# Channel-major decay sums, the product with Wo in three fp32r products, and a reordered start of the tile in a gated linear attention kernel

## The chip, the cores and the metric

The kernel runs on one core of a Trainium2 chip. A core has five engines that run their own programs and meet at semaphores: TensorE (PE in the rows) for matrix products, VectorE (DVE), ScalarE (ACT), GpSimd (POOL) and SyncE (SP), which issues most of the DMAs. Products land in PSUM, in eight banks; everything else lies in SBUF. The metric is the device time of one execution in microseconds (us); lower is better.

## The reference

The input is x of 8 x 1024 tokens with 512 channels. The first layer normalizes x, multiplies by W_in and adds a depooled context (an exponentially decayed running sum over patches). The second layer is what the change touches: gated linear attention with a dense branch (q1, k1) and a branch of four experts (q2, k2), where every channel has its own log decay at every token. Cut to its core:

```python
def chunk_gla(q, k, v, gk, C=64):
    g = jnp.cumsum(gc, axis=1)                  # log decays summed within a chunk
    g_last = g[:, -1]
    qg = qc * jnp.exp(g)
    kg = kc * jnp.exp(-g)
    A = jnp.einsum('cthd,cshd->chts', qg, kg)
    A = A * jnp.tril(jnp.ones((C, C), q.dtype))
    o_intra = jnp.einsum('chts,cshe->cthe', A, vc)
    k_out = kc * jnp.exp(g_last[:, None] - g)
    chunk_kv = jnp.einsum('cthd,cthe->chde', k_out, vc)
    decay = jnp.exp(g_last)
    # scan over chunks: S = S * decay + chunk_kv; o_inter = qg @ S
...
gk1 = jax.nn.log_sigmoid(x @ Wg1a @ Wg1b + bg1) / 16      # and gk2 in the same way
k2 = jax.nn.softmax(x @ Wka @ Wkb, axis=-1)               # over the 64 channels of a head
o = o_dense + o_sparse.sum(axis=1)
o = o * lax.rsqrt(jnp.mean(o * o, axis=-1, keepdims=True) + EPS) * norm_w
o = o * (g * jax.nn.sigmoid(g))
return o @ Wo
```

There are 8 heads of 64 channels. The experts' decays count only where a token is routed to the expert (top 1 of 4), and q2 and k2 are scaled by the routing weight.

## The kernel before

The tokens are cut into 64 tiles of 128. Each engine has one hand-written program, and a call `step(i, u)` in each of them works on three tiles at a time: `a = i` in the first layer, `b = i - 1` in the projections and decays, `c = i - 2` in attention, state and output. Four steps are unrolled, the rest runs in a loop of two steps, and two more steps drain the pipe. An engine does its instructions strictly in the order written; `at(engine, s["x"], tile)` makes it wait until event x of that tile has happened. So the order of the code is the order of the work, and a wait holds up all that stands behind it on its engine.

What is to be known of the steps around the change:

- **Decay sums.** `gate_l` holds the log decays, 128 tokens x 2 x 512 channels. PE multiplies them by a triangular matrix (`cum_mat`, and `cum_mat2` masked to tokens of the same expert), lines 820 and 826, one product of 512 columns each. The sums come out with tokens in the rows. ACT makes exp(+g) and exp(-g) of each (`e1p`, `e1m`, `e2p`, `e2m`). The sums of whole chunks, channels in rows, are made apart, with sixteen small products of 2 or 8 columns (lines 867 and 869, eight pairs of a kind, written to `dec`).
- **Decayed q and k.** DVE multiplies q1 by e1p (line 1186) and q2 by e2p (line 1190); POOL multiplies k1 by e1m (448) and the softmax numerator of k2 by e2m (452); DVE scales the latter by the routing weight and the softmax's denominator (line 1231, `kt2`). PE then turns all four (`turn`, four 128 x 128 transposes, line 680), and ACT copies the results out of PSUM (lines 615 to 622).
- **Output.** DVE makes the variance `o_var` of o (1198), POOL its inverse root `o_rs` (441), DVE the normed `o_n` (1225). PE turns o_n, ACT copies it (`o_t`, 599), and PE multiplies by `wo_s` in four fp32 products, two at line 894, two at line 901. Between the two pairs PE turns `x1`, the first layer's result for tile a.
- **First layer's result.** DVE makes x1 (1243), its statistics (1246 to 1254), then `dec_first` (1258, a 128 x 20 product of the chunk decay with a mask), then `xn_lo` (1263), then the residual `x1_late` (1268). ACT makes `xn_hi` from the turned x1 (627). POOL makes the inverse root rs2 (461) as soon as DVE has the variance, and behind it the state times the decay (465, 128 x 1280).
- **Start of a step.** On PE: the experts' attention scores (line 707), then the low-rank product `low` of xn (lines 692 to 694), then the turn of the raw input `xs`, then the token count: two small bf16 products with `tri_bound` (773, 774), then the dense scores (707). `tri_bound` (1034) is the first DVE instruction of a step, so it stands right behind x1_late of the step before.

A product of "split" operands (`times`) is three fp32r products, hi x hi, hi x lo and lo x hi, in which x = x_hi + x_lo:

```python
mm(dst, x_hi[:, k, :], w_hi[:, k, :], start=(k == 0), stop=False)
mm(dst, x_hi[:, k, :], w_lo[:, k, :], start=False, stop=False)
return mm(dst, x_lo[:, k, :], w_hi[:, k, :], start=False, stop=(k == KC - 1))
```

The rows print one line for helpers, so tiles and their forms tell the groups apart. Names in rows are cut: `k` is k1 or k2, `q_t` any turned q, `pair_a`, `pair_o`, `pair_r` and `pair_z` are pairs of PSUM banks.

Of the kernel before, what the change touches and what calls it, by code (L numbers as in the profile page):

```python
# [46 lines left out]
def xattn_ffn(nc, x, ctx_in, lens, w_in, b_in, g_res, g_init, wq, wk, wv, wqa, wqb, wka, wkb,  # L47
# [14 lines left out]
    with stack:  # L62
        def sb(name, shape, dt=F32):
            return stack.enter_context(nc.sbuf_tensor(name, shape, dt))

# [100 lines left out]
        e1p = sb("e1p", [P, D])  # L166
        e1m = sb("e1m", [P, D])
        e2p = sb("e2p", [P, D])
        e2m = sb("e2m", [P, D])
# [1124 lines left out]
```

## Time and profile before

| | |
|---|---|
| time, median of 3 runs | 2476.96 us (2476.94 to 2478.38) |
| the profiled execution's own time | 2478.13 us |
| its span, first to last instruction | 2476.0 us |
| TensorE clock granted, mean | 0.990 of full speed |
| PE busy | 2398.0 us, 97% of the span |
| DVE busy | 1953.2 us, 79% |
| ACT busy | 1214.5 us, 49% |
| POOL busy | 1079.2 us, 44% |

A row of a timeline gives start and duration in us, engine, source line, operation, output <- inputs, and size; x4 means four instructions in a row drawn as one. A bracket at the end is the idle time of the engine just before, and what ended it. Matmuls overlap, so what a group of PE takes is read from its start to the start of the next, not from its duration. A tile's work repeats with a fixed period, so a time may be carried by one period to meet rows of the neighbouring step.

### The profile page before, as it was taken

The numbers are of one execution on the slowest core, as the hardware profiler recorded it, in microseconds if no ns is written. First come the engines' busy times: TensorE is split into PE (matmuls) and PEld (weight loads), VectorE is DVE, ScalarE is ACT, GpSimd is POOL, SyncE is SP. The second block draws the span as 40 slices with busy tenths as digits, with TensorE's granted clock in tenths as the row PEclk, the third lists the DMA queues.
The fourth block names the chain that finished last, engine by engine and source line by source line (L and its number), as shares of the span: only waits on it lengthen the run. The fifth ranks groups of instructions, "written<-read, shape, count | busy, mean of one in ns | idle before, by whom it ended". The sixth has DMA issues, their size and how long they took to land.

```text
span 2476.0 us, 47861 instructions
## 1 busy us (share of the span) xinstructions
PE 2398.0 (97%) x16047; PEld 1728.3 (70%) x16047; DVE 1953.2 (79%) x4332; ACT 1214.5 (49%) x2387; POOL 1079.2 (44%) x804
## 2 busy tenths in 40 slices
PE   3599999999999999999999999999999999999997
PEld 2377777777777777777777777777777777777775
DVE  6687787787787787787788788778778778778775
ACT  2254555555455455455455455455455545545542
POOL 1235435444444444444443543543544444444452
PEclk9799999999999999999999999999999999999998
DMA  4223223323323323322322322322322332332320
GB/s 130 26 38 44 26 38 42 25 38 42 30 35 42 32 33 41 42 23 40 42 24 39 42 25 39 42 25 38 42 25 38 42 28 36 42 31 34 41 17 9
DMA packets 44976, 91.09 MB, mean 37 GB/s; under 512 B 9044, under 2 KB 9140, under 8 KB 44952
## 3 DMA queue, kind: packets, MB, share of 16 engines
q1 hardware_dynamic: 39904, 89.20, 28.7%
q10 hardware_dynamic: 5048, 1.59, 0.3%
q8 instruction: 13, 0.21, 0.0%
q14 instruction: 11, 0.09, 0.0%
HBM read 57.22 MB, written 16.78 MB: 30 GB/s over the span
## 4 chain that ended last, share of the span: by engine, by line
PE 96%; DVE 3%; POOL 0%; ACT 0%; issue 0%; SPq 0%; DMA 0%; DVEq 0%; POOLq 0%
PE pair_r L692 11%; PE pair_r L694 10%; PE pair_r L693 10%; PE pair_a L707 6%; PE pair_o L713 5%; PE pair_a L850 5%; PE pair_o L894 5%; PE pair_o L901 4%; PE pair_o L720 3%; PE pair_z L820 3%; PE pair_z L826 3%; PE pair_a L728 3%; PE pair_o L867 2%; PE pair_r L728 2%; PE pair_a L680 2%; PE pair_o L869 2%
## 5 line engine op out<-in xcount | busy, mean ns | idle before, releaser
L439 POOL TENSOR_TENSOR o<-o,g_silu 128x512 f32<-128x512 f32 x64 | 101.4, 1584 | 770.7 <-ACT o_n L586 770.7
L416 POOL TENSOR_TENSOR rs_a<-var_a,minus_half 128x2 f32<-128x2 f32 x64 | 45.0, 704 | 457.4 <-DVE var_a L1075 457.4
L594 ACT ACTIVATE v_e<-pair_r,onehot_rs 128x512 f32<-128x512 f32 x256 | 155.0, 689 | 128.8 <-PE pair_a L850 128.8
L1231 DVE SCALAR_TENSOR_TENSOR kt<-e2m,fac,k_rec 128x512 f32<-128x512 f32 x64 | 109.1, 1705 | 74.4 <-POOL e2m L452 74.4
L707 PEld LDWEIGHTS pair_a<-q_t,k_t 64*128 64x128 f32 x2048 | 124.3, 187 | 53.4 <-issue 49.4
L707 PE MATMUL pair_a<-q_t,k_t 64*128 64x128 f32 x2048 | 148.7, 285 | 1.9 <-DVE pair_a L1038 1.4
L465 POOL TENSOR_TENSOR state<-state,dec 128x1280 f32<-128x1280 f32 x64 | 149.0, 2328 | 2.4 <-DVE state L1236 2.4
L421 POOL TENSOR_TENSOR state<-state,dec_first 128x1280 f32<-128x1280 f32 x64 | 149.4, 2334 | 0.3
L527 ACT CAST xhat_hi<-pair_o 128x512 fp32r<-128x512 f32 x64 | 37.4, 585 | 226.1 <-PE pair_o L680 226.1
L599 ACT COPY o_t<-pair_a 128x512 f32<-128x512 f32 x64 | 37.4, 585 | 224.2 <-PE pair_a L680 224.2
L1263 DVE TENSOR_TENSOR xn_lo<-pair_z,xn_hi 128x512 fp32r<-128x512 f32 x64 | 44.3, 692 | 125.0 <-ACT xn_hi L627 125.0
L713 PEld LDWEIGHTS pair_o<-v,att 128*128 128x128 f32 x1024 | 120.7, 194 | 25.2 <-issue 23.6
L713 PE MATMUL pair_o<-v,att 128*128 128x64 f32 x1024 | 129.6, 280 | 1.4 <-DVE att L1094 1.4
L850 PE MATMUL pair_a<-v_e,kt 128*64 128x256 f32 x1024 | 125.6, 388 | 3.3 <-DVE o L1182 3.3
L692 PE MATMUL pair_r<-wv_hi,xn_hi 128*128 128x512 f32 x256 | 126.7, 495 | 0.0
L1147 DVE SCALAR_TENSOR_TENSOR gate_l<-gate_l,pair_z 128x1024 f32<-128x1024 f32 x64 | 78.1, 1221 | 60.0 <-ACT gate_l L557 60.0
L850 PEld LDWEIGHTS pair_a<-v_e,kt 128*64 128x64 f32 x1024 | 68.1, 137 | 79.4 <-issue 47.9
L894 PE MATMUL pair_o<-wo_s,o_t 128*128 128x512 f32 x256 | 121.9, 599 | 0.7 <-ACT o_t L599 0.7
L901 PE MATMUL pair_o<-wo_s,o_t 128*128 128x512 f32 x256 | 120.4, 593 | 0.0
L452 POOL TENSOR_TENSOR e2m<-k_exp,e2m 128x512 f32<-128x512 f32 x64 | 111.7, 1745 | 0.0
L692 PE MATMUL pair_r<-wq_hi,xn_hi 128*128 128x512 f32 x256 | 111.4, 435 | 0.0
L692 PE MATMUL pair_r<-w_in_hi,xhat_hi 128*128 128x512 f32 x256 | 109.3, 427 | 0.0
(370 smaller groups left out, 7535.1 us busy)
## 6 DMA issues: line engine op xcount, KB each, us to landing
ctx<-in_ctx SPq DMA_DIRECT2D x64, 512.0 KB, 3.6
xs<-in_x SPq DMA_DIRECT2D x64, 256.0 KB, 3.7
depool_last<-depool SPq DMA_DIRECT2D x64, 256.0 KB, 11.1
out<-x_late SPq DMA_DIRECT2D x64, 256.0 KB, 2.0
ctx<-in_L_xattn_W_in SPq DMA_DIRECT2D x1, 1024.0 KB, 6.6
wo_s<-in_L_ffn_Wo SPq DMA_DIRECT2D x4, 256.0 KB, 9.2
q<-in_L_ffn_Wq SPq DMA_DIRECT2D x2, 256.0 KB, 10.6
b_in_s<-in_L_xattn_b_in ACTq DMA_DIRECT2D x1, 256.0 KB
```

What stands on the lines that cost most here:

```text
L421: g.tensor_tensor(state[:, :, :, :], state[:, :, :, :], dec_first[:, pc, :, :].unsqueeze(3).to_broadcast([P, PAIRS, SLOTS, DK]), ALU.mult) ...
L465: g.tensor_tensor(state[:, :, :, :], state[:, :, :, :], dec[:, pc, 1, :, :].unsqueeze(3).to_broadcast([P, PAIRS, SLOTS, DK]), ALU.mult).th ...
L594: last = sc.mul(v_e[:, e, :], bank[3][:, :], onehot_rs[:, e:e + 1])
L692: mm(dst, x_hi[:, k, :], w_hi[:, k, :], start=(k == 0), stop=False)
L693: mm(dst, x_hi[:, k, :], w_lo[:, k, :], start=False, stop=False)
L694: return mm(dst, x_lo[:, k, :], w_hi[:, k, :], start=False, stop=(k == KC - 1))
L707: last = mm(pair_a[:, j, pr * P:(pr + 1) * P], kt[rows(j), pr, :], qt[rows(j), pr, :], start=first and pr == 0, stop=not first, skip_group ...
L713: mm(pair_o[:, j, pr * DK:(pr + 1) * DK], att1[:, j, pr, :], v[:, pc, head_cols(pr, j)], start=(pr == 0), stop=False, skip_group_check=True)
L728: last = mm(pair[:, j, :].rearrange("p (e a d) -> p a e d", e=NE, a=2)[:, pr % 2], q2_t[rows(j), pr, :], state[rows(j), pr, 1:SLOTS, :], s ...
L850: last = mm(bank[bk][rows(j), which * NE * DK:(which + 1) * NE * DK], kt2[:, hd], v_e[:, :, hd], start=True, stop=True)
L894: mm(bank[2][:, :], o_t[:, k, :], wo_s[:, k, :], start=(k == 0), stop=False)
L901: last = mm(bank[2][:, :], o_t[:, k, :], wo_s[:, k, :], start=False, stop=(k == KC - 1))
```

## The change

The diff makes five changes, and moves instructions by writing them in another order.

1. Decay sums are made with channels in the rows: `gate_l` is now the stationary operand, in chunks of 128 channels, and `cum_mat1` / `cum_mat2` (widened by eight columns that give the chunk sums of the experts) move. Eight products of 128 or 136 columns, all ahead of the second routed product, take the place of the two of 512 and the sixteen small ones. The second routed product waits for ACT's exponentials of the first of them (gt3).
2. PE turns q1, k1, q2 and k2 before the decay. DVE multiplies each in PSUM by e1 or e2 (`decayed`, four times). ACT's four copies, DVE's two products and `kt2`, and POOL's two products go. DVE gets a tiny `k2_fac` (128 x 8), POOL one product k2_exp x k2_fac. The decayed keys are needed with tokens in the rows too, so PE turns k1 and k2_t once more, and ACT copies these 128 x 1024 values.
3. The product with Wo is made as `times` with `wo_hi`, `wo_lo` and a split o: ACT makes the high part, DVE the low one (`o_t_lo`, in the buffer of `xhat_lo`). Wo is scaled and split before the loop on POOL and ACT; DVE loses its scaling there.
4. x1 is turned behind the whole product with Wo; the turn of xs and the token count stand ahead of low.
5. On DVE, q1_t and k1_t stand between var2 and dec_first.

Core of the diff:

```diff
+    g.tensor_scalar(wo_rows[k], wo_rows[k], norm_col[:, 0:1], 0.0, ALU.mult, ALU.add).then_inc(s["wo_scaled"], 1)
+for k in range(KC):
+    pool.wait_ge(s["wo_rounded"], k + 1)
+    g.tensor_tensor(wo_lo[:, k, :], wo_rows[k], wo_hi[:, k, :].bitcast(F32), ALU.subtract).then_inc(s["wo_split"], 1)
...
-        at(pool, s["gt1_exped"], b)
-        at(pool, s["k1_copied"], b)
-        at(pool, s["kvd_made"], b - 2)
-        at(pool, s["k1_turned"], b - 1)
-        g.tensor_tensor(kt1[:, pb, :], k1[:, :], e1m[:, :], ALU.mult).then_inc(s["kt1_made"], 1)
-        at(pool, s["gt2_exped"], b)
-        at(pool, s["k2_exped"], b)
-        at(pool, s["kt2_made"], b - 1)
-        g.tensor_tensor(e2m[:, :], k2_exp[:, :], e2m[:, :], ALU.mult).then_inc(s["k2d_made"], 1)
+        at(pool, s["k2_faced"], b)
+        g.tensor_tensor(heads(k2_exp[:, :]), heads(k2_exp[:, :]), over_heads(k2_fac[:, :]),
+                        ALU.mult).then_inc(s["k2s_made"], 1)
...
+        sc.copy(e1[:, :, :, 63], triu[:, P - 1:P].unsqueeze(2).to_broadcast([P, 2, PAIRS])).then_inc(s["dec_exped"], 1)
...
+        sc.copy(o_t_hi[:, :, :], bank[6][:, :].rearrange("p (c t) -> p c t", c=KC)).then_inc(s["o_hi_made"], 1)
...
+        moved(pe, x_in, a, pa)
+        at(pe, s["dep_copied"], a - 1)
+        turn(4, xs[:, pa]).then_inc(s["xhat_turned"], 1)
+
+        at(pe, s["tri_made"], a)
+        mm(bank[3][:, 0:P], ones_b[:, :], tri_bound[:, :], start=True, stop=True)
+        mm(bank[3][:, P:P + 1], tri_bound[:, :], ones_b[:, 0:1], start=True, stop=True).then_inc(s["cum_made"], 1)
...
+        turn(0, k1)
+        turn(1, k2_t[:, :, :].rearrange("p a t -> p (a t)")).then_inc(s["kt_turned"], 1)
...
-        mm(bank[0][:, :], cum_mat[:, :], gate_l[:, 0, :], start=True, stop=True).then_inc(s["gt1_made"], 1)
+        at(pe, s["q2_copied"], b)
+        mm(bank[6][:, 0:P + 2 * NE], gate_l[:, 1, 3 * P:4 * P], cum_mat2[:, :], start=True, stop=True).then_inc(s["gt3_made"], 1)
+        for k in range(3):
+            last = mm(bank[1][:, k * (P + 2 * NE):(k + 1) * (P + 2 * NE)], gate_l[:, 1, k * P:(k + 1) * P],
+                      cum_mat2[:, :], start=True, stop=True)
+        last.then_inc(s["gt2_made"], 1)
+        for k in range(KC):
+            last = mm(bank[0][:, k * P:(k + 1) * P], gate_l[:, 0, k * P:(k + 1) * P], cum_mat1[:, :],
+                      start=True, stop=True)
+        last.then_inc(s["gt1_made"], 1)
     if live(c):
         at(pe, s["q2_copied"], c + 1)
         at(pe, s["k2_subbed"], c + 1)
+        at(pe, s["gt3_exped"], c + 1)
         routed(1, pair_a).then_inc(s["o_made"], 1)
     if live(b):
-        mm(bank[1][:, :], cum_mat2[:, :], gate_l[:, 1, :], start=True, stop=True).then_inc(s["gt2_made"], 1)
 
...
-            mm(bank[2][:, 2 * k:2 * k + 2], gate_l[:, 0, k * P:(k + 1) * P], half_z[:, :],
-               start=True, stop=True)
-            last = mm(bank[2][:, 8 + 8 * k:16 + 8 * k], gate_l[:, 1, k * P:(k + 1) * P],
-                      z2_half[:, :, :].rearrange("p j e -> p (j e)"), start=True, stop=True)
-        last.then_inc(s["dec_made"], 1)
...
-        at(pe, s["qt1_made"], b)
+        at(pe, s["kv1_added"], b - 1)
+        turn(5, q2).then_inc(s["q2_turned"], 1)
+        at(pe, s["k2s_made"], b)
+        at(pe, s["gt1_exped"], b)
+        turn(0, k2_exp).then_inc(s["k2_turned"], 1)
         at(pe, s["v_copied"], b)
-        turn(3, e1p).then_inc(s["q1_turned"], 1)
-        at(pe, s["kt1_made"], b)
+        turn(3, q1).then_inc(s["q1_turned"], 1)
         at(pe, s["state_added"], b - 1)
         at(pe, s["dep_copied"], b + 1)
-        turn(4, kt1[:, pb]).then_inc(s["k1_turned"], 1)
-        at(pe, s["qt2_made"], b)
-        at(pe, s["kv1_added"], b - 1)
-        turn(5, e2p).then_inc(s["q2_turned"], 1)
-        at(pe, s["kt2_made"], b)
-        at(pe, s["gt1_exped"], b)
-        turn(0, kt2).then_inc(s["k2_turned"], 1)
+        turn(4, k1).then_inc(s["k1_turned"], 1)
     if live(c):
         at(pe, s["o_t_made"], c)
-        at(pe, s["dec_exped"], c + 1)
-        for k in range(2):
-            mm(bank[2][:, :], o_t[:, k, :], wo_s[:, k, :], start=(k == 0), stop=False)
+        pe.wait_ge(s["wo_split"], KC)
+        for k in range(KC):
+            last = times(bank[2][:, :], o_t_hi, o_t_lo, wo_hi, wo_lo, k)
+        last.then_inc(s["y_made"], 1)
     if live(a):
         at(pe, s["x1_made"], a)
         at(pe, s["gt2_exped"], a - 1)
         turn(1, x1).then_inc(s["xn_turned"], 1)
-    if live(c):
-        for k in range(2, KC):
-            last = mm(bank[2][:, :], o_t[:, k, :], wo_s[:, k, :], start=False, stop=(k == KC - 1))
-        last.then_inc(s["y_made"], 1)
...
-dve.wait_ge(s["weights_in"], 16 * WEIGHTS)
-then(ve.tensor_scalar(wo_s[:, :, :], wo_s[:, :, :], norm_col[:, 0:1], None, ALU.mult))
...
-    if live(b):
-        at(dve, s["gt1_exped"], b)
-        at(dve, s["q1_copied"], b)
-        ve.tensor_tensor(e1p[:, :], q1[:, :], e1p[:, :], ALU.mult).then_inc(s["qt1_made"], 1)
-        at(dve, s["gt2_exped"], b)
-        at(dve, s["q2_copied"], b)
-        at(dve, s["q2_turned"], b - 1)
-        ve.tensor_tensor(e2p[:, :], q2[:, :], e2p[:, :], ALU.mult).then_inc(s["qt2_made"], 1)
...
+        ve.tensor_scalar(k2_fac[:, :], k2_rec[:, :], fac[:, 0:1], None, ALU.mult).then_inc(s["k2_faced"], 1)
...
-    if live(b):
-        at(dve, s["k2d_made"], b)
-        at(dve, s["k2_reced"], b)
-        at(dve, s["kv1_made"], b - 1)
-        ve.scalar_tensor_tensor(heads(kt2[:, :]), heads(e2m[:, :]), fac[:, 0:1], over_heads(k2_rec[:, :]),
-                                ALU.mult, ALU.mult).then_inc(s["kt2_made"], 1)
...
+        at(dve, s["o_hi_made"], c)
+        ve.tensor_tensor(o_t_lo[:, :, :], bank[6][:, :].rearrange("p (c t) -> p c t", c=KC),
+                         o_t_hi[:, :, :].bitcast(F32), ALU.subtract).then_inc(s["o_t_made"], 1)
+
+    def decayed(dst, bk, e, n, made):
+
+        return ve.tensor_tensor(dst, bank[bk][:, :].rearrange("p (a t) -> p a t", a=PAIRS), e[:, n, :, :],
+                                ALU.mult).then_inc(made, 1)
+
+    if live(b):
+        at(dve, s["q2_turned"], b)
+        at(dve, s["gt2_exped"], b)
+        at(dve, s["o_made"], b - 1)
+        decayed(q2_t[:, :, :], 5, e2, 0, s["q2_t_made"])
+        at(dve, s["k2_turned"], b)
+        at(dve, s["kt_turned"], b - 1)
+        decayed(k2_t[:, :, :], 0, e2, 1, s["k2_t_made"])
     if live(a):
...
+        at(dve, s["q1_turned"], b)
         at(dve, s["dec_exped"], b)
+        at(dve, s["o_base_made"], b - 1)
+        decayed(q1_t[:, :, :], 3, e1, 0, s["q1_t_made"])
+        at(dve, s["k1_turned"], b)
+        decayed(k1_t, 4, e1, 1, s["k1_t_made"])
         at(dve, s["state_first"], b - 2)
         ve.tensor_scalar(dec_first[:, pb, :, :], dec[:, pb, 0, :, :], keep[:, bass.ds(b, 1)], None,
                          ALU.mult).then_inc(s["dec_kept"], 1)
```

What stands on DVE at the end of a step and the beginning of the next, before (`resid` is the first layer's sum without the product, `stat2`, `mv2`, `var2` lead to its variance, `keep` is 0 at the start of a sequence):

```order
L1243 SCALAR_TENSOR_TENSOR x1<-pair_r,rs_a,resid 128x512 [waits x1_moved,xn_turned,resid_made,w_made]
L1246 BN_STATS stat2<-x1 128x6 [waits x1_made]
...
L1254 TENSOR_SCALAR var2<-mv2 128x1 [waits x1_rs,x1_mean]
L1258 TENSOR_SCALAR dec_first<-dec,keep 128x20 [waits state_first,dec_exped]
L1263 TENSOR_TENSOR xn_lo<-pair_z,xn_hi 128x512 [waits xn_hi_made]
L1268 TENSOR_TENSOR x1_late<-pair_o,x1_late 128x512 [waits x1_moved,y_made]
...
L1034 TENSOR_SCALAR tri_bound<-triu_b,bound 128x128
```

and after:

```order
L1251 SCALAR_TENSOR_TENSOR x1<-pair_r,rs_a,resid 128x512 [waits x1_moved,xn_turned,resid_made,w_made]
L1254 BN_STATS stat2<-x1 128x6 [waits x1_made]
...
L1262 TENSOR_SCALAR var2<-mv2 128x1 [waits x1_rs,x1_mean]
L1235 TENSOR_TENSOR q1_t<-pair_r,e1 128x512 [waits o_base_made,dec_exped,q1_turned]
L1235 TENSOR_TENSOR k1<-pair_o,e1 128x512 [waits k1_turned]
L1271 TENSOR_SCALAR dec_first<-dec,keep 128x20 [waits state_first]
L1276 TENSOR_TENSOR xn_lo<-pair_z,xn_hi 128x512 [waits xn_hi_made]
L1281 TENSOR_TENSOR x1_late<-pair_o,x1_late 128x512 [waits x1_moved,y_made]
...
L1038 TENSOR_SCALAR tri_bound<-triu_b,bound 128x128
```

A line of "..." stands for rows left out. Two products that read PSUM (q1_t and k1, which is k1_t's buffer) now stand between var2 and dec_first; xn_lo, x1_late and tri_bound still follow dec_first.

PE from the turn of o_n to the dense scores, before:

```order
L680 MATMUL pair_a<-ident,o_n 128x128 [waits kv0_added,o_n_made]
...
L680 MATMUL pair_r<-ident,e1p 128x128 [waits v_copied,qt1_made]
...
L680 MATMUL pair_o<-ident,kt1 128x128 [waits dep_copied,state_added,kt1_made]
...
L894 MATMUL pair_o<-wo_s,o_t 128x512 [waits dec_exped,o_t_made]
...
L680 MATMUL pair_z<-ident,x1 128x128 [waits gt2_exped,x1_made]
...
L901 MATMUL pair_o<-wo_s,o_t 128x512 x2
L707 MATMUL pair_a<-q2_t,k2_t 128x128 [waits o_t_made,k2_t_made,q2_t_made]
...
L692 MATMUL pair_o<-low_hi,xn_hi 128x260 [waits res_made,xn_lo_made]
...
L680 MATMUL pair_o<-ident,xs 128x128 [waits x_in1,dep_copied,k1_t_made,q1_t_made]
...
L773 MATMUL pair_r<-tri_bound,ones_b 128x128 [waits tri_made]
L774 MATMUL pair_r<-ones_b,tri_bound 128x1
L707 MATMUL pair_a<-q1_t,k1_t 128x128 [waits a2_masked]
```

and after:

```order
L687 MATMUL pair_a<-ident,o_n 128x128 [waits kv0_added,o_n_made]
...
L693 MATMUL pair_o<-wo_hi,xhat_hi 128x512 [waits wo_split,o_t_made]
...
L687 MATMUL pair_z<-ident,x1 128x128 [waits gt2_exped,x1_made]
...
L708 MATMUL pair_a<-q2_t,k2_t 128x128 [waits o_t_made,k2_t_made,q2_t_made]
...
L687 MATMUL pair_o<-ident,xs 128x128 [waits x_in1,dep_copied,k1_t_made,q1_t_made]
...
L767 MATMUL pair_r<-tri_bound,ones_b 128x128 [waits tri_made]
L768 MATMUL pair_r<-ones_b,tri_bound 128x1
L693 MATMUL pair_o<-low_hi,xn_hi 128x260 [waits res_made,xn_lo_made]
...
L687 MATMUL pair_z<-ident,k1 128x128 x4
L687 MATMUL pair_z<-ident,k2_t 128x128 x4
L708 MATMUL pair_a<-q1_t,k1 128x128 [waits a2_masked]
```

The turn of xs and the two products with tri_bound moved ahead of low, the second turns of the keys came in behind it, and Wo stands in one piece ahead of x1.

## Rows read from the trace of the kernel before

**Rows 1.** Page: busy share, granted clock by slices; then chain by engine.

```profile
PEclk9799999999999999999999999999999999999998
...
PE 96%; DVE 3%; POOL 0%; ACT 0%; issue 0%; SPq 0%; DMA 0%; DVEq 0%; POOLq 0%
```

**Rows 2.** Timeline of PE, one period, steps around 1003 to 1040.

```profile
1003.25 0.63 PE L680 MATMUL pair_a<-ident,o_n 128*128 128x128 f32 x4
...
1005.47 1.88 PE L894 MATMUL pair_o<-wo_s,o_t 128*128 128x512 f32 x4
1007.18 0.60 PE L680 MATMUL pair_z<-ident,x 128*128 128x128 f32 x4
...
1009.43 1.16 PE L707 MATMUL pair_a<-q_t,k_t 64*128 64x128 f32 x16
1010.52 0.39 PE L692 MATMUL pair_o<-low_hi,xn_hi 128*128 128x260 f32 x1
...
1012.07 0.60 PE L680 MATMUL pair_o<-ident,xs 128*128 128x128 f32 x4
1012.51 0.22 PE L773 MATMUL pair_r<-tri_bound,ones_b 128*128 128x128 bf16 x1
...
1018.20 0.50 PE L692 MATMUL pair_r<-wk_hi,xn_hi 128*128 128x512 f32 x1
...
1021.18 0.50 PE L736 MATMUL pair_a<-w_up_hi,up_hi 64*128 64x512 f32 x2
...
1025.97 1.12 PE L820 MATMUL pair_z<-gate_l,cum_mat 128*128 128x512 f32 x2
...
1038.26 0.38 PE L867 MATMUL pair_o<-half_z,gate_l 128*128 128x2 f32 x2
...
1040.07 0.63 PE L680 MATMUL pair_a<-ident,o_n 128*128 128x128 f32 x4
```

**Rows 3.** Timeline of DVE: output norm, x1 and the end of that step.

```profile
1032.89 0.53 DVE L1198 TENSOR_SCALAR o_var<-o_ss 128x8 f32<-128x8 f32 x1
...
1036.07 0.89 DVE L1225 TENSOR_TENSOR o_n<-o,o_rs 128x512 f32<-128x512 f32 x1
...
1041.10 0.75 DVE L1243 SCALAR_TENSOR_TENSOR x<-pair_r,rs_a,resid 128x512 f32<-128x512 f32 x1 [0.89 <-issue]
...
1042.83 0.15 DVE L1254 TENSOR_SCALAR var<-mv 128x1 f32<-128x1 f32 x1
1043.02 0.24 DVE L1258 TENSOR_SCALAR dec_first<-dec,keep 128x20 f32<-128x20 f32 x1
1045.26 0.69 DVE L1263 TENSOR_TENSOR xn_lo<-pair_z,xn_hi 128x512 fp32r<-128x512 f32 x1 [2.01 <-ACT xn_hi L627]
1046.36 0.69 DVE L1268 TENSOR_TENSOR x_late<-pair_o,x_late 128x512 f32<-128x512 f32 x1 [0.41 <-PE pair_o L901]
1046.97 0.24 DVE L1034 TENSOR_SCALAR tri_bound<-triu_b,bound 128x128 bf16<-128x128 bf16 x1
```

**Rows 4.** Timeline of POOL in the same step.

```profile
1031.80 1.59 POOL L439 TENSOR_TENSOR o<-o,g_silu 128x512 f32<-128x512 f32 x1 [11.79 <-ACT o_n L586]
1033.49 1.64 POOL L441 TENSOR_TENSOR o_rs<-o_var,minus_half 128x8 f32<-128x8 f32 x1
1035.11 1.30 POOL L448 TENSOR_TENSOR kt<-k,e1m 128x512 f32<-128x512 f32 x1
...
1043.06 0.61 POOL L461 TENSOR_TENSOR rs<-var,minus_half 128x1 f32<-128x1 f32 x1 [2.06 <-DVE var L1254]
1043.64 2.33 POOL L465 TENSOR_TENSOR state<-state,dec 128x1280 f32<-128x1280 f32 x1
```

**Rows 5.** Timeline of ACT in the same step.

```profile
1040.74 0.58 ACT L599 COPY o_t<-pair_a 128x512 f32<-128x512 f32 x1 [3.52 <-PE pair_a L680]
...
1044.64 0.59 ACT L627 CAST xn_hi<-pair_z 128x512 fp32r<-128x512 f32 x1 [1.14 <-PE pair_z L680]
```

**Rows 6.** Timeline of DVE in the prologue.

```profile
69.43 1.28 DVE L1007 TENSOR_SCALAR wo_s<-wo_s,norm_col 128x2048 f32<-128x2048 f32 x1
```

More of the change, by code:

```diff
@@ L165, in xattn_ffn @@
         k2_rec = sb("k2_rec", [P, H])
[L166 to L169, printed above, removed]
+        k2_fac = sb("k2_fac", [P, H])
+        e1, e2 = (sb(n, [P, 2, PAIRS, P]) for n in ("e1", "e2"))
         dec = sb("dec", [P, 2, 2, PAIRS, SLOTS])
         dec_first = sb("dec_first", [P, 2, PAIRS, SLOTS])
-        kt1 = sb("kt1", [P, 2, D])
-        kt2 = sb("kt2", [P, D])
+        kt = sb("kt", [P, 2, D])
         q1_t = sb("q1_t", [P, PAIRS, P])
-        k1_t = sb("k1_t", [P, PAIRS, P])
+        k1_t = k1[:, :].rearrange("p (a t) -> p a t", a=PAIRS)
         q2_t = sb("q2_t", [P, PAIRS, P])
@@ L193, in xattn_ffn @@
         w_z_rows = gate_l
-        scratch = [v[:, n, :].rearrange("p (c n) -> p c n", n=P) for n in range(2)] + [q2_t[:, :, :], kt2[:, :].rearrange("p (c n) -> p c n", n=P)]
+        scratch = [v[:, n, :].rearrange("p (c n) -> p c n", n=P) for n in range(2)] + [q2_t[:, :, :], k2_t[:, :, :]]
         lens_i = lens_rows[0:NCOL, :]
@@ new lines, in step @@
+                    for n in range(2):
+                        sc.activation(e2[:, n, 3, :], bank[6][:, 0:P], ACT.Exp, scale=1.0 - 2.0 * n)
+                    sc.activation(dv[:, 3, :, 1:SLOTS], bank[6][:, P:P + 2 * NE].rearrange("p (j e) -> p j e", j=2),
+                                  ACT.Exp).then_inc(s["gt3_exped"], 1)
+                    sums2 = bank[1][:, 0:3 * (P + 2 * NE)].rearrange("p (a n) -> p a n", a=3)
+                    at(act, s["gt2_made"], b)
+                    for n in range(2):
+                        sc.activation(e2[:, n, 0:3, :], sums2[:, :, 0:P], ACT.Exp, scale=1.0 - 2.0 * n)
@@ new lines, in step @@
+                    for j in range(2):
+                        last = sc.activation(dv[:, 0:3, j, 1:SLOTS], sums2[:, :, P + NE * j:P + NE * (j + 1)], ACT.Exp)
+                    last.then_inc(s["gt2_exped"], 1)
+                    at(act, s["gt1_made"], b)
+                    at(act, s["k1_t_made"], b - 1)
+                    for n in range(2):
+                        last = sc.activation(e1[:, n, :, :], bank[0][:, :].rearrange("p (a t) -> p a t", a=PAIRS), ACT.Exp,
+                                             scale=1.0 - 2.0 * n)
@@ L681, in turn @@
                 return last
-            def product(bk, lhs_t, w):
-                for k in range(KC):
-                    last = mm(bank[bk][:, :], lhs_t[:, k, :], w[:, k, :], start=(k == 0), stop=(k == KC - 1))
-                return last
             def times(dst, x_hi, x_lo, w_hi, w_lo, k):
@@ L756, in step @@
                     attention(k2_t, q2_t, True).then_inc(s["a2_made"], 1)
-                if live(b):
-                    at(pe, s["xn_lo_made"], b)
-                    at(pe, s["res_made"], b - 2)
-                    for k in range(KC):
-                        last = times(bank[2][:, 0:2 * P + NE], xn_hi, xn_lo, low_hi, low_lo, k)
-                    last.then_inc(s["low_made"], 1)
                 if live(c):
@@ L774, in step @@
                     mm(bank[3][:, P:P + 1], tri_bound[:, :], ones_b[:, 0:1], start=True, stop=True).then_inc(s["cum_made"], 1)
+                if live(b):
+                    at(pe, s["xn_lo_made"], b)
+                    at(pe, s["res_made"], b - 2)
+                    for k in range(KC):
+                        last = times(bank[2][:, 0:2 * P + NE], xn_hi, xn_lo, low_hi, low_lo, k)
+                    last.then_inc(s["low_made"], 1)
                 if live(c):
+                    turn(0, k1)
+                    turn(1, k2_t[:, :, :].rearrange("p a t -> p (a t)")).then_inc(s["kt_turned"], 1)
                     at(pe, s["a2_masked"], c)
@@ L849, in step @@
                                 hd = slice((2 * pr + j) * DK, (2 * pr + j + 1) * DK)
-                                last = mm(bank[bk][rows(j), which * NE * DK:(which + 1) * NE * DK], kt2[:, hd],
+                                last = mm(bank[bk][rows(j), which * NE * DK:(which + 1) * NE * DK], kt[:, 1, hd],
                                           v_e[:, :, hd], start=True, stop=True)
```

121 lines of the change are left out of this document (60 added, 61 removed).

## The prediction

> **What bounds the kernel now.** The page comes first: the chain of work that ended last is PE for 96% of the span, and the granted clock is nine tenths of full speed or more, so at or near the 2.4 GHz level, in all slices but the second and the last [rows 1]. Then the timeline of PE over one period: from the turn of o_n at 1003.25 to the next at 1040.07 is 36.82 us, and the groups follow each other with no idle bracket [rows 2]. So PE's work is the time, as long as nothing makes PE wait. Then DVE, POOL and ACT at the end of the step, to see what is late next [rows 3 to 5]. There the other engines have slack: tri_bound is written by 1047.21 [rows 3], and PE uses it at 1012.51 + 36.82 = 1049.33 [rows 2], 2.1 us later. That slack is what the change spends.
>
> **PE's work, part by part, per tile [rows 2].**
> - Product with Wo. Its two halves and the turn of x1 take 1005.47 to 1009.43 = 3.96; a turn takes 0.44 (xs, 1012.07 to 1012.51), so the four fp32 products cost 3.52. Twelve fp32r products of the same size (wk) take 1018.20 to 1021.18 = 2.98. Saving 0.54.
> - The sixteen small products run from 1038.26 to 1040.07. Saving 1.81.
> - Decay sums: two products of 512 columns at 1.12 become 1056 columns in eight pieces. By columns that adds 0.07; I take 0.1. Piecewise cost could show as a matmul that waits for its weights; that end is a rival below.
> - Two more turns: 2 x 0.44 = 0.88.
>
> Sum: -0.54 - 1.81 + 0.1 + 0.88 = -1.37 a tile. Of the 64 tiles' steps, less the fill of the pipe, 62 are full ones, so -85 us if PE never waits. The second routed product waits for gt3, but six more products of the sums, some 1.7 us, stand between; ACT's short exponentials fit, and I cost that wait at nothing. So too the wait of the score product on DVE's q2_t and k2_t: Wo's 2.98 covers it.
>
> **What the other engines do.** Call S the start of PE's turn of o_n, and carry the times of before over.
> - ACT starts its copy of o_t 0.67 after S (1040.74 against 1040.07) for 0.58 [rows 2, 5]. After the change that is o's high part, so DVE's o_t_lo runs S+1.28 to 1.88, then q2_t and k2_t. DVE's products of this size with one operand in PSUM step by 0.6: x1_late to tri_bound is 0.61 [rows 3]. So x1 starts at S+3.08; before it was S+1.03.
> - From x1's start to var2's end is 1042.98 - 1041.10 = 1.88 [rows 3]: S+4.96. Then q1_t at S+5.00, k1_t at S+5.60, and dec_first could start at S+6.20.
> - POOL starts rs2 0.08 after var2 ends and the state product 0.58 later, for 2.33 [rows 3, 4]: S+5.62 to S+7.95. **So dec_first now falls inside POOL's state product.** Before, it starts at 1043.02, ahead of both of them (1043.06 and 1043.64), and takes 0.24.
> - Behind dec_first on DVE's queue are xn_lo, x1_late and tri_bound; PE waits for tri_bound.
> - PE itself: o_n's turn 0.47, four turns 1.76, Wo 2.98, x1's turn 0.44, scores 1.09 (1009.43 to 1010.52), xs 0.44 [rows 2]: it stands before the token count at S+7.18. Before, low (1.55) stood ahead of that, so the reordering takes cover away.
>
> **Does POOL hold DVE up there?** The trace of before has no dec_first under POOL's product, so its cost is bounded: zero, or until POOL ends. Two rows speak for the second. o_var is a tensor_scalar of 128x8 from SBUF to SBUF and takes 0.53, while var2, of the same kind, takes 0.15; POOL's product of o began at 1031.80 and ends at 1033.39, and o_var ends at 1033.42 [rows 3, 4]. o_n, with two operands in SBUF, starts at 1036.07 while POOL's kt runs until 1036.41, and ends 0.55 after that [rows 3, 4]. A product that reads PSUM isn't held: x_late and xn_lo keep 0.69 [rows 3], though xn_lo begins at 1045.26 under the state product (to 1045.97) [rows 4]. dec_first is nearest to o_var: a small tensor_scalar, SBUF to SBUF. I take the hold.
>
> The Trainium skill, page "SBUF — State Buffer", section "Who interferes with whom", states it as a rule: DVE and GpSimd share a port pair, whoever issues first has it for the whole instruction, and the other blocks; tensor_scalar and two-SBUF-operand products can be caught, a product with one SBUF operand not. It speaks against this change, and the rows of o_var, o_n and xn_lo agree with it; no run here yet shows dec_first under the state product.
>
> **The stall.** Held, dec_first ends with POOL's product, and the next follow: xn_lo from S+7.96, x1_late from 8.56 (a step of 0.60), tri_bound from 9.17 to 9.41. With 0.06 for the signal, an estimate, PE starts the token count at S+9.47 instead of S+7.18: it waits 2.29, more than the 1.37 saved. From the token count to the next o_n PE took 27.56 before (1012.51 to 1040.07) [rows 2]; now low follows it (+1.55), the two turns (+0.88), sums (+0.1), less the small products (-1.81), and a wait of the context product on DVE's sum that I estimate at 0.05: 28.33. Period 9.47 + 28.33 = 37.80, which is 0.98 over 36.82. 62 x 0.98 = +60.8. The prologue's DVE loses 1.28 us of scaling that lay on its path [rows 6]; POOL and ACT, idle there, take it over: -1.3.
>
> The profiled execution took 2478.13, of which the span is 2476.0; the median of the runs is 2476.96, 1.17 lower. Predicted: 2478.13 + 60.8 - 1.3 = 2537.6 as such an execution, and about **2537** as a median.
>
> **Rivals.**
> - *k2_fac is held too (slower still).* k2_fac is also a small SBUF tensor_scalar, and it falls under POOL's o_rs (1.64 long) [rows 4]; o_rs depends on o_var just before it. Held to o_rs's end, it delays the state sums and o_n by up to 0.8, and o_n then meets POOL's resid and waits for that. Worked out against PE's arrival at the turn of o_n, this costs 0.1 to 1.0; I take 0.6. Period 38.4: 2537 + 62 x 0.6 = 2574, at worst 2599. For it: the same two rows. Against it: no row shows a DVE instruction caught under a short POOL power.
> - *No hold (faster; the other side).* dec_first runs at S+6.20, xn_lo waits for ACT's xn_hi as before. That starts 0.64 after x1's turn (1044.64 against 1007.18 + 36.82) and takes 0.59 [rows 2, 5]: xn_lo at S+6.47, x1_late 7.07, tri_bound 7.68 to 7.92, PE at S+7.98. It waits 0.80; period 36.31, which is -0.51. 62 x -0.51 - 1.3 = -33: 2444. The point from which it decides: the stall must stay under 1.37. Against it: o_var and o_n.
> - *PE never waits for tri_bound.* 2477 - 1.3 - 81 = about 2394. It needs x1 some 2 us earlier than ACT and DVE can give it.
> - *Weight loads in series.* If the eight pieces each waited for their stationary operand, the sums would cost some 1.6 more: with the hold 37.80 + 1.6, 2537 + 99 = 2636. Against it: low's twelve products of 260 columns take 1.55, 0.13 each, each with new weights [rows 2]; such a load in series would show there.
> - *The clock falls.* PE idles 2.29 in each period. At the 1.2 GHz level each microsecond of PE's work costs a second one, so 2 us of it behind each wait would add 62 x 2 to 2537: 2661. The rows show full speed in a loop without idle time [rows 1], so they speak neither for it nor against it.
>
> On the weight loads the Trainium skill, page "TensorE: Matmul & The Clock Gate", Part 3, "What overlaps and what doesn't", says that a weight load overlaps running products only when the row group differs. By that rule low would be slower than its rows; the trace disagrees.
>
> **How the numbers follow.** Hold of dec_first alone 0.38 (2520 to 2560), with k2_fac 0.30 (2540 to 2599), no hold 0.22 (2438 to 2455), weight loads 0.03, clock 0.04, PE never waiting or anything else 0.03. Of the second, about a third lies above 2585. The first two and the third together are 0.8 of the chance up to there, so the range must reach the case without a hold: 2438 to 2585. Beside it, the likeliest's own is 2520 to 2560. About 0.2%, 5 us, is what a measurement of this kernel can tell from no change. Faster by more: 0.22 and 0.01 for PE never waiting. Same: 0.04, half of it taken from the first case and half from the last, where a hold that costs PE about 1.4 us would land. Slower: the remaining 0.73.
>
> **What would show it.** Right: in the timeline of after, dec_first lasts some 1.8 and ends with POOL's state product; PE has an idle bracket of about 2.3 ahead of the token count, released by DVE's tri_bound; the period is 37.8; no small products ahead of o_n's turn; Wo takes 2.98. k2_fac's duration, 0.2 or 0.8, and an idle bracket ahead of o_n's turn decide on the first rival. Wrong: dec_first at 0.24 under POOL's product, and the bracket at 0.8. If the decay sums took well over 2 us, the weight loads are in series. A granted clock under 1.0 in the loop would point to the last rival.

## The result, and the profile after

The changed kernel takes 2566.7 us (median of 4 runs, 2566.0 to 2567.3) against 2477.1 before: a ratio of 1.036, 95% interval 1.0342 to 1.0378. It is slower by 90 us, where about 60 were forecast.

The page of after, in its order: busy time of the engines, the clock by slices, the chain, and two of the costliest groups (count | busy us, mean ns | idle time before them and what ended it). The lines of before are in [rows 1].

```profile
PE 2350.6 (92%) x16559; PEld 1805.1 (70%) x16559; DVE 2115.7 (82%) x4525; ACT 1175.3 (46%) x2455; POOL 947.4 (37%) x748
...
PEclk9799999999999999999999999999999999999999
...
PE 75%; DVE 14%; issue 8%; ACT 2%; DVEq 1%; POOL 0%; SPq 0%; DMA 0%; POOLq 0%; ACTq 0%
...
L767 PE MATMUL pair_r<-tri_bound,ones_b 128*128 128x128 bf16 x64 | 14.8, 231 | 128.8 <-DVE tri_bound L1038 128.8
...
L1271 DVE TENSOR_SCALAR dec_first<-dec,keep 128x20 f32<-128x20 f32 x64 | 112.5, 1758 | 0.0
```

PE is busy for 47 us less, yet it is no longer nearly the whole chain: 75%, not 96%. It waits 128.8 us for tri_bound, which it never did before, and dec_first takes 1758 ns on average, where [rows 3] has 0.24 us.

One period on PE, which answers to [rows 2]:

```profile
1002.88 0.66 PE L687 MATMUL pair_a<-ident,o_n 128*128 128x128 f32 x4
...
1005.03 0.48 PE L693 MATMUL pair_o<-wo_hi,xhat_hi 128*128 128x512 f32 x1
...
1007.88 0.60 PE L687 MATMUL pair_z<-ident,x 128*128 128x128 f32 x4
...
1009.50 0.66 PE L687 MATMUL pair_o<-ident,xs 128*128 128x128 f32 x4
1012.25 0.23 PE L767 MATMUL pair_r<-tri_bound,ones_b 128*128 128x128 bf16 x1 [2.09 <-DVE tri_bound L1038]
...
1028.10 0.50 PE L825 MATMUL pair_a<-cum_mat,gate_l 128*128 128x136 f32 x2
...
1030.11 1.13 PE L729 MATMUL pair_a<-state,q_t 64*128 64x256 f32 x8
...
1040.77 0.66 PE L687 MATMUL pair_a<-ident,o_n 128*128 128x128 f32 x4
```

The bracket is the wait: 2.09 us ahead of the token count. The period is 37.89 here. Wo takes 2.85, the eight pieces of the decay sums 2.01.

The same step on DVE, and then two rows of its next output norm:

```profile
1007.71 0.15 DVE L1262 TENSOR_SCALAR var<-mv 128x1 f32<-128x1 f32 x1
1007.82 0.69 DVE L1235 TENSOR_TENSOR q_t<-pair_r,e 128x512 f32<-128x512 f32 x1
1008.43 0.68 DVE L1235 TENSOR_TENSOR k<-pair_o,e 128x512 f32<-128x512 f32 x1
1009.03 1.81 DVE L1271 TENSOR_SCALAR dec_first<-dec,keep 128x20 f32<-128x20 f32 x1
1010.75 0.68 DVE L1276 TENSOR_TENSOR xn_lo<-pair_z,xn_hi 128x512 fp32r<-128x512 f32 x1
1011.35 0.67 DVE L1281 TENSOR_TENSOR x_late<-pair_o,x_late 128x512 f32<-128x512 f32 x1
1011.95 0.24 DVE L1038 TENSOR_SCALAR tri_bound<-triu_b,bound 128x128 bf16<-128x128 bf16 x1
...
1037.04 0.23 DVE L1199 TENSOR_SCALAR k_fac<-k_rec,fac 128x8 f32<-128x8 f32 x1
...
1039.08 1.64 DVE L1220 TENSOR_TENSOR o_n<-o,o_rs 128x512 f32<-128x512 f32 x1
```

And POOL beside them:

```profile
1008.47 2.33 POOL L469 TENSOR_TENSOR state<-state,dec 128x1280 f32<-128x1280 f32 x1
...
1036.26 1.64 POOL L451 TENSOR_TENSOR o_rs<-o_var,minus_half 128x8 f32<-128x8 f32 x1
...
1038.88 1.29 POOL L460 TENSOR_TENSOR resid<-depool,g_init_s 128x512 f32<-128x512 f32 x1
```

dec_first ends at 1010.84, 0.04 after POOL's state product (1010.80). o_n ends 0.55 after resid, as it did after another POOL product in [rows 3, 4]. k2_fac runs 0.23 in the middle of POOL's power o_rs: it isn't held.

PE's turn of o_n starts at 1040.77, 0.05 after o_n ends; before, o_n was done 3.1 us ahead of its turn [rows 2, 3]. The distance is 0.05 to 0.06 in every run of the changed kernel and its variants below, as short as the 0.06 from tri_bound's end to the token count, so PE has come to wait a little for o_n too. By an estimate this costs some 0.07 a period: 0.22 us pass from the start of the matmul before to that of the turn, where before 0.15 passed behind the same product. No bracket shows so short a wait.

**Where the 90 us are.** Between the third and the last token count lie 61 periods. 48 of them take 37.93 on average, 1.11 over 36.82; 13 take 39.52. That is 53 + 35 = 88; the start and the drain add 1. The 13 long ones are not in the forecast. Stretches of one of them, with the granted clock in the column behind the counts (from:to, length, then busy time of PE, PEld, DVE, ACT, POOL, then clock, DMA share, GB/s), and two groups on PE in it:

```profile
898.00:903.00 5.00, 5.00 (x35) 4.50 (x35) 2.56 (x12) 1.53 (x4) 1.20 (x2) 0.66 0.57 189
903.00:908.00 5.00, 5.00 (x24) 3.45 (x23) 4.38 (x9) 1.71 (x5) 3.60 (x3) 1.00 0.00 0
```

```profile
896.90 0.23 PE L767 MATMUL pair_r<-tri_bound,ones_b 128*128 128x128 bf16 x1 [2.10 <-DVE tri_bound L1038]
...
898.64 1.06 PE L687 MATMUL pair_z<-ident,k 128*128 128x128 f32 x4
```

After a wait of 2.10 PE runs at full speed for a while, then the turns take 1.06 instead of 0.60: for part of 898 to 903 PE is at the 1.2 GHz level.

### The profile page after: what moved, and what is told of

The parts are those of the page before. It is cut to its first block, busy times and chain, and to the rows that moved or that the text cites. A ratio compares the mean times of both kernels' runs of the same rounds, so it can differ in the third digit from the quotient of the medians.

```text
span 2565.6 us, 48717 instructions
## 1 busy us (share of the span) xinstructions
PE 2350.6 (92%) x16559; PEld 1805.1 (70%) x16559; DVE 2115.7 (82%) x4525; ACT 1175.3 (46%) x2455; POOL 947.4 (37%) x748
## 3 DMA queue, kind: packets, MB, share of 16 engines
q10 hardware_dynamic: 5048, 1.59, 0.3%
## 4 chain that ended last, share of the span: by engine, by line
PE 75%; DVE 14%; issue 8%; ACT 2%; DVEq 1%; POOL 0%; SPq 0%; DMA 0%; POOLq 0%; ACTq 0%
PE pair_r L693 11%; PE pair_r L695 9%; PE pair_r L694 9%; PE pair_o L714 5%; PE pair_a L866 5%; PE pair_a L708 3%; PE pair_o L856 3%; PE pair_o L721 3%; PE pair_a L729 3%; PE pair_z L687 3%; PE pair_r L729 2%; PE pair_z L831 2%; PE pair_a L737 2%; PE pair_o L744 2%; DVE q_t L1235 2%
## 5 line engine op out<-in xcount | busy, mean ns | idle before, releaser
L449 POOL TENSOR_TENSOR o<-o,g_silu 128x512 f32<-128x512 f32 x64 | 81.5, 1274 | 866.4 <-ACT o_n L616 866.4
L540 ACT COPY kt<-pair_z 128x1024 f32<-128x1024 f32 x64 | 64.8, 1012 | 280.6 <-PE pair_z L687 280.6
L634 ACT CAST xn_hi<-pair_z 128x512 fp32r<-128x512 f32 x64 | 37.5, 585 | 282.6 <-PE pair_z L687 282.6
L767 PE MATMUL pair_r<-tri_bound,ones_b 128*128 128x128 bf16 x64 | 14.8, 231 | 128.8 <-DVE tri_bound L1038 128.8
L465 POOL TENSOR_TENSOR rs<-var,minus_half 128x1 f32<-128x1 f32 x64 | 35.7, 559 | 253.6 <-DVE var L1262 253.6
L616 ACT ACTIVATE o_n<-o 128x512 f32<-128x512 f32 x64 | 40.3, 629 | 161.3 <-DVE o L1183 161.3
L1271 DVE TENSOR_SCALAR dec_first<-dec,keep 128x20 f32<-128x20 f32 x64 | 112.5, 1758 | 0.0
L693 PE MATMUL pair_r<-wv_hi,xn_hi 128*128 128x512 f32 x256 | 107.9, 421 | 0.0
L451 POOL TENSOR_TENSOR o_rs<-o_var,minus_half 128x8 f32<-128x8 f32 x64 | 105.2, 1643 | 6.9
L693 PE MATMUL pair_r<-wk_hi,xn_hi 128*128 128x512 f32 x256 | 107.6, 420 | 0.0
L693 PE MATMUL pair_o<-wo_hi,xhat_hi 128*128 128x512 f32 x256 | 106.0, 414 | 1.4 <-DVE xhat_lo L1230 1.4
```

The lines of the kernel that those rows point to most:

```text
L449: g.tensor_tensor(o[:, :], o[:, :], g_silu[:, pc, :], ALU.mult).then_inc(s["o_gated_made"], 1)
L451: g.tensor_tensor(o_rs[:, :], o_var[:, :], minus_half[:, :], ALU.pow).then_inc(s["o_rs_made"], 1)
L1271: ve.tensor_scalar(dec_first[:, pb, :, :], dec[:, pb, 0, :, :], keep[:, bass.ds(b, 1)], None, ALU.mult).then_inc(s["dec_kept"], 1)
```

## The experiments

Where nothing else is said, an edit is made on the changed kernel. S is the start of PE's turn of o_n.

**e1: dec_first ahead of q1_t and k1_t.**

```diff
+                    at(dve, s["dec_exped"], b)
+                    at(dve, s["state_first"], b - 2)
+                    ve.tensor_scalar(dec_first[:, pb, :, :], dec[:, pb, 0, :, :], keep[:, bass.ds(b, 1)], None, ...
                     at(dve, s["q1_turned"], b)
...
                     decayed(k1_t, 4, e1, 1, s["k1_t_made"])
-                    at(dve, s["state_first"], b - 2)
-                    ve.tensor_scalar(dec_first[:, pb, :, :], ...
```

> The changed kernel with one instruction moved: dec_first stands right behind var2, ahead of q1_t and k1_t, so it starts before POOL's state product. If POOL's state product holds dec_first (theory): dec_first lasts 0.24 instead of 1.81, xn_lo starts at S+6.34, tri_bound ends at S+7.78 and PE's wait for it falls from 2.09 to about 0.56. 62 x 1.53 = 95 less, and the steps of 39.5 us that show a lower clock go with the long idle time, another 21: about 2451 us. If it is the two products q1_t and k1_t on DVE that delay tri_bound (rival), the wait stays near 2.1 and the time near 2567.

Measured: 2466.3 us, ratio to before 0.9955 (0.9939 to 0.9972). Two rows of DVE, one of POOL, and PE's wait (us in total, times, longest):

```profile
1006.29 0.24 DVE L1266 TENSOR_SCALAR dec_first<-dec,keep 128x20 f32<-128x20 f32 x1
...
1008.83 0.47 DVE L1038 TENSOR_SCALAR tri_bound<-triu_b,bound 128x128 bf16<-128x128 bf16 x1
...
1006.91 2.33 POOL L469 TENSOR_TENSOR state<-state,dec 128x1280 f32<-128x1280 f32 x1
```

```profile
PE pair_r L767 <- DVE tri_bound L1038: 44.8, 62, 1.1
```

Moving one instruction of 0.24 us takes 100 us off. The rival (q1_t and k1_t themselves) is out. All periods are 36.56 to 36.69; none is long. The expected time was 15 too low; 10 of that fit the theory: tri_bound is an SBUF tensor_scalar too, it now comes under the state product (to 1009.24), and takes 0.47 here and 0.43 on average instead of 0.24, so the wait is 0.72 on average and not 0.56 (62 x 0.16 = 10). The other 5 are not accounted for.

**e2: the turn of xs and the token count behind low again,** as in the kernel before.

```diff
-                if live(a):
-                    moved(pe, x_in, a, pa)
-                    at(pe, s["dep_copied"], a - 1)
-                    turn(4, xs[:, pa]).then_inc(s["xhat_turned"], 1)
...
                     last.then_inc(s["low_made"], 1)
...
+                if live(a):
+                    moved(pe, x_in, a, pa)
+                    at(pe, s["dep_copied"], a - 1)
+                    turn(4, xs[:, pa]).then_inc(s["xhat_turned"], 1)
...
                 if live(c):
                     turn(0, k1)
```

The two products of the token count move along with the turn (in the lines left out).

> The changed kernel with the turn of xs and the token count behind low again, as before the change. If the hold is the cause: low needs the residual (x1_late), which stands behind dec_first too and ends at S+9.14, so PE now waits about 2.5 ahead of low, and the turn of xs and the count come behind it: the period is about 0.3 longer, 2584 us or somewhat more. If the reordering on PE is the cause (rival): the wait of 2.09 is covered by low's 1.55 as before, and the time falls by some 90 to about 2470 or below.

Measured: 2613.4 us, 1.0554 (1.0536 to 1.0572). PE's first wait; then a stretch behind one and the stretch one period later; then the token count in each of the two:

```profile
PE pair_o L693 <- DVE x_late L1281: 161.5, 62, 2.6
```

```profile
1026.00:1031.00 5.00, 5.00 (x35) 4.63 (x35) 3.50 (x13) 1.03 (x2) 0.27 (x1) 0.66 0.60 210
1065.00:1070.00 5.00, 4.31 (x44) 4.04 (x45) 4.19 (x14) 1.75 (x4) 0.00 (x0) 1.00 0.41 138
```

```profile
1028.42 0.31 PE L774 MATMUL pair_r<-tri_bound,ones_b 128*128 128x128 bf16 x1
...
1067.65 0.22 PE L774 MATMUL pair_r<-tri_bound,ones_b 128*128 128x128 bf16 x1
```

The wait moved to low and grew to 2.60, as the theory said; the reordering isn't the cause. Undisturbed periods take 38.28 to 38.30, 0.36 over those of after (0.3 expected). What was under-estimated is the clock. Counted from token count to token count, 50 of 61 periods are longer than that, by 0.5 to 1.3; but here the token count lies inside the slow stretch (0.31 instead of 0.22), so each stretch lengthens two such periods. Counted from the turn of o_n, 25 of 61 periods are long, by 1.63 on average: 41 us.

**e3: useless turns in the wait.**

```diff
+                    for _ in range(4):
+                        turn(4, xs[:, pa])
                     turn(4, xs[:, pa]).then_inc(s["xhat_turned"], 1)
```

> The changed kernel with PE turning the same xs five times instead of once ahead of the token count: 4 x 0.44 = 1.76 us of useless work inside the 2.09 that PE waits for tri_bound. If PE's idle time makes the granted clock fall in 13 of 62 steps (theory), the wait of 0.33 that is left doesn't, all periods are 37.9, and the time falls by 13 x 1.6 = 21 to about 2546 although PE does more. If those 13 steps have another cause (rival), they stay and the time stays at 2567.

Measured: 2553.0 us, 1.0309 (1.0292 to 1.0326).

```profile
1043.15 2.40 PE L687 MATMUL pair_o<-ident,xs 128*128 128x128 f32 x20
1045.89 0.23 PE L769 MATMUL pair_r<-tri_bound,ones_b 128*128 128x128 bf16 x1 [0.34 <-DVE tri_bound L1040]
```

With 0.34 of idle time instead of 2.09, and with more work, all 61 periods take 37.9, and the 13 long ones are gone: 21 us less between the third and the last token count, as expected. 6 of them are given back in the first steps and the drain, where there was no wait to fill (the third token count stands at 135.83, not 131.82).

**e4: no state product on POOL.** Of 1280 columns one element is multiplied, so the state isn't decayed there.

```diff
-                    g.tensor_tensor(state[:, :, :, :], state[:, :, :, :],
-                                    dec[:, pc, 1, :, :].unsqueeze(3).to_broadcast([P, PAIRS, SLOTS, DK]),
+                    g.tensor_tensor(state[:, 0, 0, 0:1], state[:, 0, 0, 0:1], dec[:, pc, 1, 0, 0:1],
                                     ALU.mult).then_inc(s["state_made"], 1)
```

> The changed kernel without POOL's product of the whole state with dec (one element is left of 1280 columns, so the state isn't decayed in the second half of a tile): dec_first stays in its place but has no long POOL instruction above it. If that product holds dec_first (theory): 0.24 instead of 1.81, PE's wait about 0.56, about 2451 us, as with dec_first moved. If dec_first is slow for a reason of its own, as its operands or its place (rival): 1.8 and about 2567.

Measured: 2446.6 us, a single run.

```profile
L1270 DVE TENSOR_SCALAR dec_first<-dec,keep 128x20 f32<-128x20 f32 x64 | 14.4, 225 | 0.0
```

In its late place, with its operands, dec_first takes 225 ns once nothing long runs on POOL. The wait on tri_bound is 0.51. The period, 36.31 to 36.38 in all but the first two of the 61, is the one forecast for a kernel without a hold (36.31), though that forecast had a wait of 0.80.

**e5: an order without a wait.** dec_first stands ahead of o_t_lo, x1_late ahead of xn_lo, and PE's start of a step reads:

```diff
                     turn(4, xs[:, pa]).then_inc(s["xhat_turned"], 1)
-                    at(pe, s["tri_made"], a)
...
+                if live(c):
+                    turn(0, k1)
                 if live(b):
...
                     last.then_inc(s["low_made"], 1)
-                if live(c):
-                    turn(0, k1)
+                if live(a):
+                    at(pe, s["tri_made"], a)
...
+                if live(c):
                     turn(1, k2_t[:, :, :].rearrange("p a t -> p (a t)")).then_inc(s["kt_turned"], 1)
```

> The changed kernel with its parts in an order that POOL's state product can't hold up: dec_first stands in DVE's idle time ahead of o_t_lo; x1_late stands ahead of xn_lo; PE does the turn of xs, the first second turn of the keys (k1), then low, then the token count, then the other turn. By the theory that PE's work is 37.93 - 2.09 = 35.84 a tile and that only tri_bound, xn_lo and x1_late made it wait: xn_lo ends at S+7.44, PE reaches low at S+7.50, tri_bound may be held to S+8.0 and isn't needed before S+9.05. No wait is left, period 35.85, 0.49 less than without the state product: 2446.6 - 62 x 0.49 = about 2416 us, faster than both kernels. If another engine is the limit below that (rival: DVE, which is busy 31 us of each period, or o_n, which ends just as PE needs it), a new idle time shows on PE, and the time stays above 2440.

Measured: 2404.4 us, 0.9706 (0.969 to 0.9722). The page's first row and chain, two groups of DVE by shape, and what dec_first runs beside:

```profile
PE 2319.0 (97%) x16559; PEld 1788.3 (74%) x16559; DVE 2072.9 (86%) x4525; ACT 1175.5 (49%) x2455; POOL 947.9 (39%) x748
...
PE 95%; DVE 3%; issue 0%; POOL 0%; ACT 0%; SPq 0%; DMA 0%; DVEq 0%; POOLq 0%; ACTq 0%
```

```profile
L1233 DVE TENSOR_SCALAR dec_first<-dec,keep 128x20 f32<-128x20 f32 x64 | 45.2, 706 | 0.0
L1040 DVE TENSOR_SCALAR tri_bound<-triu_b,bound 128x128 bf16<-128x128 bf16 x64 | 39.4, 616 | 0.0
```

```profile
1013.98 0.73 DVE L1233 TENSOR_SCALAR dec_first<-dec,keep 128x20 f32<-128x20 f32 x1
...
1013.08 1.60 POOL L463 TENSOR_TENSOR resid<-resid,xs 128x512 f32<-128x512 f32 x1
```

PE is the chain again, with no wait in the loop that is long enough for a bracket, and the period is 35.65. Both DVE instructions are still held, 0.71 and 0.62 long, but where nobody waits for them; dec_first now ends 0.04 after another POOL product, one of 128x512. The period is 0.2 under what was expected: in after, PE's wait was measured from the end of the turn of xs, 0.66 after its start, while here the next group starts 0.49 after it.

**e6: k2_fac made a second time, under the state product.** On e1:

```diff
                     decayed(k1_t, 4, e1, 1, s["k1_t_made"])
+                    at(dve, s["k2s_made"], b)
+                    ve.tensor_scalar(k2_fac[:, :], k2_rec[:, :], fac[:, 0:1], None, ALU.mult)
```

> The kernel with dec_first ahead, and in dec_first's old place k2_fac made a second time with the same values (128x8). In its own place it starts under POOL's power o_rs and takes 0.23. If it is the POOL instruction that makes the difference (theory: the state product holds, the power doesn't), the second k2_fac lasts about 1.6 under the state product, tri_bound is late again, PE waits about 2.1 and the time is back near 2560. If k2_fac is of a kind that isn't held (rival): 0.23, and about 2466 + 62 x 0.1 = 2472.

Measured: 2571.4 us, a single run. The two groups, the second copy first:

```profile
L1274 DVE TENSOR_SCALAR k_fac<-k_rec,fac 128x8 f32<-128x8 f32 x64 | 101.4, 1585 | 0.0
...
L1199 DVE TENSOR_SCALAR k_fac<-k_rec,fac 128x8 f32<-128x8 f32 x64 | 14.8, 231 | 2.3
```

The same instruction on the same operands takes 231 ns under POOL's power and 1585 under its product. So this power doesn't hold DVE; the kind of DVE instruction isn't the reason. The time is 11 over what was expected, which left out that the slow stretches would come back with the wait: 14 of 61 periods are long, some 22 us in all, while the wait is 2.03 on average and not 2.1.

**e7: Wo split by DVE.** On e5. In after the first token count stands at 91.24, while the kernel before has it at 87.05, and nothing above explains that.

```diff
-            for k in range(KC):
-                pool.wait_ge(s["wo_rounded"], k + 1)
-                g.tensor_tensor(wo_lo[:, k, :], wo_rows[k], wo_hi[:, k, :].bitcast(F32), ALU.subtract).then_inc(s["wo_split"], 1)
...
             last.then_inc(s["g_scaled"], 1)
+            for k in range(KC):
+                dve.wait_ge(s["wo_rounded"], k + 1)
+                ve.tensor_tensor(wo_lo[:, k, :], wo_rows[k], wo_hi[:, k, :].bitcast(F32), ALU.subtract).then_inc(s["wo_split"], 1)
```

> The order of e5, with the four low parts of Wo made by DVE in the prologue (4 x 0.6 us in the 6 us in which it waits for PE) instead of by POOL at the time at which DVE splits the other weights. In e5 DVE's four wk_lo products run from 57.80 to 64.50, 6.70 for what takes 2.41 in the kernel before, beside POOL's four products. If POOL holds DVE there too (theory): wk_lo takes 2.4 again, everything behind it comes 4.3 earlier, the first token count stands near 85.3 instead of 89.6, and the time is about 2400.1. If the eight DMAs of Wo or something else in the prologue delays DVE (rival): wk_lo stays long or the first token count stays at 89.6 or later, and the time is 2404 or more.

Measured: 2399.6 us, 0.9689 (0.9676 to 0.9702), the fastest of all. DVE in the prologue of e5, with the first of POOL's four products beside it, then DVE in that of e7:

```profile
57.80 1.77 DVE L993 TENSOR_TENSOR wk_lo<-x,wk_hi 128x512 fp32r<-128x512 f32 x1
59.49 5.08 DVE L993 TENSOR_TENSOR wk_lo<-e,wk_hi 128x512 fp32r<-128x512 f32 x3
...
57.26 1.76 POOL L415 TENSOR_TENSOR wo_lo<-o_n,wo_hi 128x512 fp32r<-128x512 f32 x1 [17.56 <-ACT wo_hi L521]
```

```profile
57.26 0.68 DVE L990 TENSOR_TENSOR wk_lo<-x,wk_hi 128x512 fp32r<-128x512 f32 x1
57.86 1.89 DVE L990 TENSOR_TENSOR wk_lo<-e,wk_hi 128x512 fp32r<-128x512 f32 x3
```

The four products take 2.5 instead of 6.8, and the first token count stands at 84.98, not 89.61. The prologue had the same hold: DVE's and POOL's splits of weights, both with two operands in SBUF, took turns, some 1.7 us for each.

## Why the prediction was right, and where its size was off

- **The hold of dec_first: right.** It was read off two rows, o_var and o_n [rows 3, 4], and dec_first behaved like o_var: forecast to start at S+6.20 and to end with POOL's product at S+7.95, it ran from S+6.15 to S+7.96. e1, e4 and e6 show the hold three ways: another time, no POOL product, another DVE instruction in the same place. The Trainium skill, page "SBUF — State Buffer", section "Who interferes with whom", has this as an exclusive lock of a shared port pair; the runs agree for POOL's products.
- **The stall: 2.29 forecast, 2.09 measured; the period 37.80 and 37.93.** tri_bound ended at S+9.31 (9.41 forecast). PE came 0.1 later than S+7.18. PE's work fell by 1.17 a tile (35.65 in e5 against 36.82) and not 1.37: Wo gained 0.67 rather than 0.54 and the sums cost about what was said, but the two turns take 0.97 rather than 0.88, and small gaps came in at seams, as 0.53 from x1's turn to the scores instead of 0.44, and some 0.07 of waiting for o_n. So the wait was 0.2 shorter than forecast and the rest of the period 0.3 longer (35.84 against 35.51): that the periods agree within 0.13 is in part luck.
- **The rival without a hold was wrong in its condition, and its price was right by luck** (period 36.31; e4 shows 36.31 to 36.38): the wait is 0.51 and not 0.80, and the rest of the period is 0.3 longer than forecast.
- **"The reordering takes cover away" didn't matter.** With low in front again PE waits ahead of low, and longer (e2), because low needs x1_late, which stands behind dec_first as tri_bound does.
- **The rival of k2_fac fell, though its 2574 is nearer to 2567 than the forecast's 2537.** k2_fac isn't held under the power: it takes 0.23 in the middle of 1.64. By the Trainium skill, page "SBUF — State Buffer", section "Who interferes with whom", the holder keeps the pair for its whole instruction. Here the trace and that rule part: this power doesn't hold DVE, or not all the time, and the measurement decides. The nearness in time is chance.
- **The clock was the step that failed in size.** It stood among the rivals, with a chance of 0.04, and the sum had nothing for it; its price assumed a fall in every period. It fell in 13 of 61 periods, at 1.59 each: 21 of the 30 us between 2537 and 2567 (another 8 are 61 x 0.13 of the period, and the start and the drain make up the rest). e3 shows that the idle time is its cause. For this the time missed the likeliest case's own range, 2520 to 2560; the wide one, 2438 to 2585, holds faster and slower kernels alike, so lying in it says little.
- **The prologue was forecast at -1.3 with "POOL and ACT, idle there, take it over".** POOL was idle, but DVE wasn't: the hold that the forecast saw in the loop was overlooked here. wk_lo lost 4.3 (e7).
- **The rival of weight loads in series fell:** eight pieces with new weights take 2.01 in all, where the rival added 1.6 to the forecast's 2.3.

What stays open: why a power on POOL lets DVE pass, and why with equal waits of 2.09 the clock falls in some steps and not in others.

## What to carry to other kernels

Before a small instruction is moved on DVE, look at what POOL runs at the new time: a tensor_scalar of 20 columns, or a product of two SBUF operands, may last as long as POOL's product does, and all that is queued behind it comes late. Products that read one operand from PSUM pass; put those under POOL's long ones, and the SBUF ones into idle time. And a change that shortens the busiest engine's work by 1.2 us can lose 90 us if the order leaves a wait on it; the same change in another order gained 73 (e5), and 77 with the split of Wo moved as well (e7).
